# Cross attention: on the vector engine, the context splits of the third and fourth group placed behind the copies of transposed probabilities

## The chip, the cores and the metric

One core of one Trainium2 chip runs the whole program. The time is device time in microseconds of one launch, from several executions. The engines go by their profile names: PE (matrix), DVE (vector), ACT (scalar), POOL (GpSimd) and SP, which here only starts DMAs. They run their own instruction streams in order and wait for each other by semaphores.

## The reference, cut to what matters

Six layers run one behind the other on 8 x 64 rows of 512 numbers. Layers A (the first) and D (the fourth) are cross attentions of these rows to a context of 8 x 1601 rows. The two differ in the scores: A takes their magnitude, D adds a bias.

```python
def _L0_xattn_ref(q, k, v, Wq, bq, Wk, bk, Wv, bv, Wo, bo):     # k = v = ctx_1024
    qh, kh, vh = (proj(q, Wq, bq), proj(k, Wk, bk), proj(v, Wv, bv))
    scores = jnp.abs(jnp.einsum('bhsd,bhtd->bhst', qh, kh) / math.sqrt(D_K))
    attn = jax.nn.softmax(scores, axis=-1)
    out = jnp.einsum('bhst,bhtd->bhsd', attn, vh)
    concat = out.transpose(0, 2, 1, 3).reshape(B, S, D_MODEL)
    return concat @ Wo.T + bo
...
# _L1_xattn_ref: no abs; logits = logits + attn_bias; the same softmax, values and output
...
x = x + _L0_xattn_ref(_layernorm(x, axis=-1), ctx_1024, ctx_1024, ...)
...
x = x + _L1_xattn_ref(_layernorm(x, axis=-1), ctx_1024, fside_SxS2_0, ...)
```

## The kernel before

Each cross attention takes the 8 batches one by one (b = 0 to 7), and in a batch the 16 heads in four groups (g = 0 to 3; "the third and fourth group" are g = 2 and g = 3). `batches` writes batch 0 out, runs batches 1 to 6 as a loop and writes batch 7 out; `more` is true for all but the last.

The context of a batch comes in four quarters of 402 rows. Keys and values are made with three matmuls each from a high and a low part: ACT rounds a raw quarter to its high part (`split_ctx` of `cross_scalar`, line 301), and DVE takes the difference as its low part (`split_ctx` of `cross_vector`, line 641, semaphore `ctx_lo`). "Split c" below is DVE's of quarter c. The splits of the next batch are done during groups 2 and 3 of the current one. PE's key units of the next batch's first group, k16 to k19, each wait for the split of their quarter: k16 for split 0, k19 for split 3. SP reloads a raw quarter once its split is done (line 263).

Within a group PE makes scores, ACT (in A) writes their magnitudes, DVE takes maxima (line 670; in D line 668 adds the bias and takes the maxima in one go), ACT the exponentials (line 345), and DVE normalises (lines 681 and 683) in two halves, j = 0 and 1. Then PE transposes each half (line 539): T0 for j = 0 and T1 for j = 1. Each is eight transposes into two banks of PSUM that ACT empties (line 352), and five into two further banks that DVE empties with a pair of copies (lines 690 and 692, semaphore `probsT_out_dve`). T1 uses the same banks, so its five last transposes wait for DVE's pair for T0. Between T0 and T1 stands half a key unit, and behind T1 a whole one: k15 in group 2, k19 in group 3. PE's order at this place:

```python
def probsT(b, g, j):                       # PE
    pe.wait_ge(s["probs_ready"], 2 * G + (j + 1))
    for half in range(2):
        if j:
            pe.wait_ge(s["probsT_out_act" if half == 0 else "probsT_out_dve"], ...)
...
keys(b, k + 2, half=0); probsT(b, g, 0); keys(b, k + 2, half=1); probsT(b, g, 1); keys(b, k + 3)   # g = 1, 2
keys(b, 18, half=0);    probsT(b, 3, 0); keys(b, 18, half=1);    probsT(b, 3, 1); keys(b, 19)      # g = 3
```

The order of all work is written out by hand, engine by engine; no scheduler changes it.

Of the kernel before, what the change touches and what calls it, by code (L numbers as in the profile page):

```python
# [68 lines left out]
def build(nc, a, out):  # L69

    top = ExitStack()
    with top:
# [551 lines left out]
        def cross_vector(dve, m):  # L624
# [12 lines left out]
            def split_ctx(b, c):  # L637

                dve.wait_ge(s["ctx_hi"], b * 4 + (c + 1))
                cols_ = slice(c * TQ, (c + 1) * TQ)  # L640
                dve.tensor_tensor(m.lo[:, :, cols_], m.raw[:, c], m.hi[:, :, cols_].bitcast(F32),  # L641
                                  ALU.subtract).then_inc(s["ctx_lo"], 1)

            def scores(b, g, at, pairs=(0, 1)):

                G = b * NG + g
                for j in pairs:
                    done = {"a": j, 2: 2 + j, 3: 4 + j}[at]
                    if m.biased:
                        dve.wait_ge(s["score_full"], G * 6 + (done + 1))  # L650
                    else:
                        dve.wait_ge(s["score_abs"], G * 6 + ({"a": j, 2: 2 + 2 * j, 3: 3 + 2 * j}[at] + 1))
                    if m.biased:
                        settle(dve)
                    z = S_BANK + 2 * j
                    if at == "a":
                        dst = m.p[:, j, 0:2 * TQ].rearrange("p (c t) -> p c t", c=2)
                        src, mx = PB[:, z:z + 2, 0:TQ], m.mx[:, j, 0:1]
                        t0, n = 0, 2 * TQ
                    else:  # L660
                        t0, n = at * TQ, TQ if at == 2 else TLAST
                        dst = m.p[:, j, t0:t0 + n]
                        src, mx = PB[:, z + at % 2, 0:n], m.mx[:, j, at - 1:at]
                    if m.biased:
                        side = m.bias[:, t0:t0 + n]
                        if at == "a":
                            side = side.rearrange("p (c t) -> p c t", c=2)
                        ins = dve.tensor_tensor_reduce(dst, src, side, 1.0, NEG, ALU.add, ALU.max, mx)  # L668
                    else:
                        ins = dve.tensor_reduce(mx, m.p[:, j, t0:t0 + n], AX.X, ALU.max)  # L670
                    ins.then_inc(s["score_out"], 1)

            def negmax(b, g, j):
                G = b * NG + g
                dve.wait_ge(s["score_out"], G * 6 + (4 + 2 * j))
                dve.tensor_reduce(m.nm[:, j:j + 1], m.mx[:, j, :], AX.X, ALU.max, negate=True).then_inc(s["max_neg"], 1)

            def normalise(b, g, j):
                G = b * NG + g
                dve.wait_ge(s["exp_done"], 2 * G + (j + 1))  # L680
                dve.reciprocal(m.rec[:, j:j + 1], m.sum[:, j:j + 1]).then_inc(s["recip_done"], 1)
                dve.wait_ge(s["recip_done"], 2 * G + (j + 1))
                dve.tensor_scalar(m.p[:, j, 0:T], m.p[:, j, 0:T], m.rec[:, j:j + 1], None, ALU.mult)\
                   .then_inc(s["probs_ready"], 1)

            def probsT(b, g, j):

                G = b * NG + g
                dve.wait_ge(s["probsT_full"], G * 4 + (2 * j + 2))
                dve.tensor_copy(m.pT[:, HALF:TC - 1, j * P:(j + 1) * P],  # L690
                                PB[:, S_BANK + 2, :].rearrange("p (c n) -> p c n", c=4)).then_inc(s["probsT_out_dve"], 1)
                dve.tensor_copy(m.pT[0:TL, TC - 1, j * P:(j + 1) * P], PB[0:TL, S_BANK + 3, 0:P])\
                   .then_inc(s["probsT_out_dve"], 1)
# [11 lines left out]
            def batch(b, prev, more):  # L705
                for g in range(NG):
                    G = b * NG + g
                    if not isinstance(b, int) or G:
                        dve.wait_ge(s["probsT_full"], G * 4)
                    scores(b, g, "a")  # L710
                    if g == 3 and more:
                        split_ctx(b + 1, 2)
                    for j in range(2):
                        scores(b, g, 2, (j,))
                        scores(b, g, 3, (j,))
                        negmax(b, g, j)
                    normalise(b, g, 0)
                    normalise(b, g, 1)
                    if g == 2 and more:
                        split_ctx(b + 1, 0)  # L720
                    if g == 3 and more:
                        split_ctx(b + 1, 3)
                    probsT(b, g, 0)
                    if g < 3 or more:
                        probsT(b, g, 1)
                    if g == 2 and more:
                        split_ctx(b + 1, 1)

            batches(dve, batch)
            probsT(B, -1, 1)  # L730
            residual(dve, m.layer, s["x_biased"], s["y_full"], OUT_BANK)
# [1877 lines left out]
```

## Time and profile before

| | us |
|---|---|
| median of 3 runs | 3023.85 |
| lowest, highest | 3019.28, 3027.33 |
| the profiled execution, its own time | 3023.15 |
| its span in the profile | 3021.3 |
| PE busy (share of the span) | 2747.1 (91%) |
| DVE busy | 1513.4 (50%) |
| ACT busy | 1409.3 (47%) |

The profile is of one execution. The chain of waits goes back from the last instruction and tells which engine held up the end. The timeline lists instructions in order of time; a bracket at a row's end is the time that the engine sat idle just before, and what ended it.

### The profile page before, as it was taken

What the parts mean: (1) busy time and instruction counts of PE and PEld (TensorE: products, weight loads), DVE (VectorE), ACT (ScalarE), POOL (GpSimd) and SP (SyncE); (2) the same over time, 40 slices, a digit from 0 to 9 for tenths busy, and PEclk for the clock granted to TensorE, in tenths of its full rate; (3) what the DMA queues carried; (4) which work ended last, traced back from release to release, by engine and by line L of the source; (5) the groups of instructions that cost most, each with busy time, mean ns of one, the idle gap of its engine ahead of it and who ended that gap; (6) DMA issues with size and microseconds to landing.
All of it is one profiled execution on the core that took longest, in us unless ns stands there. A gap on an engine that the chain in (4) does not pass through costs nothing.

```text
span 3021.3 us, 46275 instructions
## 1 busy us (share of the span) xinstructions
PE 2747.1 (91%) x18830; PEld 2066.5 (68%) x18830; DVE 1513.4 (50%) x2199; ACT 1409.3 (47%) x1949; POOL 313.6 (10%) x220
## 2 busy tenths in 40 slices
PE   7999999999997878999999999998977787699996
PEld 5787787787775565788788888875422233588885
DVE  4423423532535553352354245234689926488887
ACT  4545644644643231343354344333444325377774
POOL 1000000000000000000000000000088720200001
PEclk9999999999998989999999999999978899699998
DMA  4101101100002030310011011002000040499996
GB/s 148 44 2 45 45 1 44 45 23 23 15 1 106 1 114 25 119 45 12 34 45 34 12 45 45 1 15 76 15 28 0 0 162 3 182 354 358 353 360 208
DMA packets 72837, 240.67 MB, mean 80 GB/s; under 512 B 9624, under 2 KB 10264, under 8 KB 62528
## 3 DMA queue, kind: packets, MB, share of 16 engines
q1 hardware_dynamic: 71376, 233.78, 21.7%
q0 software_dynamic: 1280, 4.20, 0.4%
q8 instruction: 149, 2.44, 0.3%
q14 instruction: 32, 0.26, 0.0%
HBM read 225.83 MB, written 12.12 MB: 79 GB/s over the span
## 4 chain that ended last, share of the span: by engine, by line
PE 74%; DVE 12%; ACT 5%; issue 5%; DMA 2%; POOL 1%; DVEq 0%; SPq 0%; ACTq 0%; POOLq 0%
PE banks L496 19%; PE banks L484 15%; PE banks L2169 5%; PE banks L2193 5%; PE banks L504 5%; PE banks L539 5%; DVE banks L1688 3%; PE banks L864 2%; PE banks L554 2%; PE banks L1138 2%; DVE E_weighed L1697 1%; DVE A_ctx_lo L641 1%; PE banks L442 1%; PE banks L1181 1%; PE banks L1540 1%
## 5 line engine op out<-in xcount | busy, mean ns | idle before, releaser
L670 DVE TENSOR_REDUCE A_maxima<-A_probs 128x1 f32<-128x402 f32 (+1 forms) x192 | 128.5, 704 | 418.3 <-ACT A_probs L333 416.6
L668 DVE CUSTOM_DVE_ANT_0 D_probs<-banks,D_score_bias 128x402 f32<-128x402 f32 (+1 forms) x192 | 131.5, 713 | 384.3 <-PE banks L504 298.3
L2326 DVE TENSOR_TENSOR F_w_lo<-F_raw,F_w_hi 128x2048 fp32r<-128x2048 f32 x120 | 272.2, 2290 | 63.9 <-ACT F_w_hi L1989 62.1
L1989 ACT ACTIVATE F_w_hi<-F_raw 128x2048 fp32r<-128x2048 f32 x120 | 227.0, 1919 | 25.9 <-PE banks L2113 16.7
L1600 PE MATMUL banks<-E_weighed,ident 128*128 128x512 f32 x256 | 148.5, 735 | 64.4 <-POOL E_weighed L1450 51.3
L484 PE MATMUL banks<-A_ctx_hi,A_wk_hi 128*128 128x402 f32 x512 | 191.4, 374 | 1.2 <-DVE A_queriesT L700 1.2
L484 PE MATMUL banks<-D_ctx_hi,D_wk_hi 128*128 128x402 f32 x512 | 189.9, 371 | 0.0
L484 PE MATMUL banks<-A_ctx_hi,A_wk_lo 128*128 128x402 f32 x512 | 178.6, 349 | 0.0
L484 PE MATMUL banks<-A_ctx_lo,A_wk_hi 128*128 128x402 f32 x512 | 177.7, 347 | 0.0
L484 PE MATMUL banks<-D_ctx_hi,D_wk_lo 128*128 128x402 f32 x512 | 177.5, 347 | 0.0
L484 PE MATMUL banks<-D_ctx_lo,D_wk_hi 128*128 128x402 f32 x512 | 176.4, 345 | 0.0
L315 ACT ACTIVATE D_values<-banks 128x512 f32<-128x512 f32 (+1 forms) x104 | 62.1, 597 | 225.9 <-PE banks L496 225.9
L496 PE MATMUL banks<-D_wv_hi,D_ctx_hi 128*128 128x512 f32 (+1 forms) x416 | 166.3, 400 | 0.0
L496 PE MATMUL banks<-A_wv_hi,A_ctx_hi 128*128 128x512 f32 (+1 forms) x416 | 166.3, 400 | 0.0
L315 ACT ACTIVATE A_values<-banks 128x512 f32<-128x512 f32 (+1 forms) x104 | 62.1, 597 | 222.9 <-PE banks L496 222.9
L1600 PEld LDWEIGHTS banks<-E_weighed,ident 128*128 128x128 f32 x256 | 57.2, 234 | 156.4 <-POOL E_weighed L1450 65.3
L496 PE MATMUL banks<-A_wv_hi,A_ctx_lo 128*128 128x512 f32 (+1 forms) x416 | 164.0, 394 | 0.0
L496 PE MATMUL banks<-D_wv_hi,D_ctx_lo 128*128 128x512 f32 (+1 forms) x416 | 164.0, 394 | 0.0
L496 PE MATMUL banks<-A_wv_lo,A_ctx_hi 128*128 128x512 f32 (+1 forms) x416 | 163.9, 394 | 0.0
L496 PE MATMUL banks<-D_wv_lo,D_ctx_hi 128*128 128x512 f32 (+1 forms) x416 | 163.9, 394 | 0.0
L308 ACT ACTIVATE D_keysT<-banks,D_biases 128x402 f32<-128x402 f32 x128 | 75.7, 591 | 181.4 <-PE banks L484 181.4
L1458 POOL TENSOR_TENSOR E_drives<-E_w_in_x,E_B_and_C 128x1024 f32<-128x1024 f32 x64 | 148.3, 2349 | 95.9 <-DVE E_B_and_C L1647 95.9
(434 smaller groups left out, 6164.9 us busy)
## 6 DMA issues: line engine op xcount, KB each, us to landing
F_raw<-in_F_w_dram SPq DMA_DIRECT2D x120, 1024.0 KB, 6.0
A_ctx_raw<-in_ctx_dram SPq DMA_DIRECT2D x32, 804.0 KB, 4.3
D_ctx_raw<-in_ctx_dram SPq DMA_DIRECT2D x32, 804.0 KB, 4.4
C_w_raw<-in_C_w_qkv_dram SPq DMA_DIRECT2D x4, 1536.0 KB, 7.2
slot_rows_in<-F_tok SPq DMA_DIRECT2D x1, 3840.0 KB, 20.1
F_rows_in<-slot_rows_in SPq DMA_DIRECT2D x15, 256.0 KB, 5.3
slot_rows_out<-F_rows_out SPq DMA_DIRECT2D x14, 256.0 KB, 5.6
F_w_in<-in_F_w_in_dram SPq DMA_DIRECT2D x1, 3072.0 KB, 9.8
```

The source lines that it names most:

```text
L484: last = pe.matmul(PB[:, z, 0:TQ], m.wk[w][:, k, g * P:(g + 1) * P], x[:, k, c * TQ:(c + 1) * TQ], start=(k == 0 and w == 0 and x is m.hi) ...
L496: last = pe.matmul(PB[0:r, z, :], x[:, k, c * P:c * P + r], m.wv[w][:, k, :], start=(n == 0), stop=(n == 3 * KC - 1))
L504: return pe.matmul(PB[:, S_BANK + 2 * j + c % 2, 0:TQ], m.qblk[r, g, :], m.kT[r, c * TQ:(c + 1) * TQ], start=True, stop=True)
L539: last = pe.transpose(PB[0:r, z, c % 4 * P:(c % 4 + 1) * P], m.p[:, j, c * P:c * P + r], ident[:])
L668: ins = dve.tensor_tensor_reduce(dst, src, side, 1.0, NEG, ALU.add, ALU.max, mx)
L670: ins = dve.tensor_reduce(mx, m.p[:, j, t0:t0 + n], AX.X, ALU.max)
L1458: pool.tensor_tensor(m.dr[:, q % NB], at(m.du, c).unsqueeze(1).to_broadcast([P, SU, N]), m.bc[:, q * SU:(q + 1) * SU, :], ALU.mult).then_i ...
L1600: last = pe.matmul(PB[:, par, :], ident[:], m.wh[:, q % NB, j, :], start=False, stop=(q == NU - 1 and j == SU - 1))
L1989: act.activation(m.whi[j][:, n % 2, :], m.raw[j][:, n % 2, :], ACT.Copy).then_inc(s[f"w{j + 1}_hi"], 1)
L2169: last = pe.matmul(PB[:, U_BANK, :], m.xg[i % 2][x][:, k, :], w[0][:, n % 2, k * FB * P:(k + 1) * FB * P], start=False, stop=(k == KC - 1 ...
L2193: last = pe.matmul(PB[:, Y_BANK, :], m.h[x][:, n % 2, c * P:(c + 1) * P], w[1][:, n % 2, c * D:(c + 1) * D], start=(q == 0 and c == 0 and ...
L2326: dve.tensor_tensor(m.wlo[j][:, n % 2, :], m.raw[j][:, n % 2, :], m.whi[j][:, n % 2, :].bitcast(F32), ALU.subtract).then_inc(s[f"w{j + 1}_ ...
```

## The change

In `batch` of `cross_vector` the splits 0 (in group 2) and 3 (in group 3) of the next batch change their place behind the two normalisations. Split 0 goes behind both pairs of copies, directly ahead of split 1. Split 3 goes behind the first pair only. Both layers use this code, seven batches of each.

```diff
                     normalise(b, g, 0)
                     normalise(b, g, 1)
-                    if g == 2 and more:
-                        split_ctx(b + 1, 0)
+                    probsT(b, g, 0)
                     if g == 3 and more:
                         split_ctx(b + 1, 3)
-                    probsT(b, g, 0)
                     if g < 3 or more:
                         probsT(b, g, 1)
                     if g == 2 and more:
+                        split_ctx(b + 1, 0)
                         split_ctx(b + 1, 1)
```

DVE in layer A, batch 0, group 2, as one piece of the difference (L683 is the second normalisation, L641 a split, L690 and L692 a pair of copies):

```order
 L683 TENSOR_SCALAR A_probs<-A_probs,A_recip 128x1601 [waits A_recip_done]
-L641 TENSOR_TENSOR A_ctx_lo<-A_ctx_raw,A_ctx_hi 128x4x402 [waits A_ctx_hi]
-L690 COPY A_probs<-banks 128x4x128 [waits A_probsT_full]
-L692 COPY A_probs<-banks 65x128
-L690 COPY A_probs<-banks 128x4x128 [waits A_probsT_full]
-L692 COPY A_probs<-banks 65x128
-L641 TENSOR_TENSOR A_ctx_lo<-A_ctx_raw,A_ctx_hi 128x4x402 [waits A_ctx_hi]
+L690 COPY A_probs<-banks 128x4x128 [waits A_probsT_full]
+L692 COPY A_probs<-banks 65x128
+L690 COPY A_probs<-banks 128x4x128 [waits A_probsT_full]
+L692 COPY A_probs<-banks 65x128
+L641 TENSOR_TENSOR A_ctx_lo<-A_ctx_raw,A_ctx_hi 128x4x402 [waits A_ctx_hi] x2
```

The first of two splits moved over both pairs, so that the two now stand in a row ahead of group 3's maxima.

DVE in layer A, batch 0, group 3, as the next piece of the difference:

```order
 L683 TENSOR_SCALAR A_probs<-A_probs,A_recip 128x1601 [waits A_recip_done]
+L690 COPY A_probs<-banks 128x4x128 [waits A_probsT_full]
+L692 COPY A_probs<-banks 65x128
 L641 TENSOR_TENSOR A_ctx_lo<-A_ctx_raw,A_ctx_hi 128x4x402 [waits A_ctx_hi]
-L690 COPY A_probs<-banks 128x4x128 [waits A_probsT_full]
-L692 COPY A_probs<-banks 65x128
 L690 COPY A_probs<-banks 128x4x128 [waits A_probsT_full]
 L692 COPY A_probs<-banks 65x128
```

The first pair moved ahead of the split, and the second stayed behind it. The loop's body and layer D are moved alike; the other engines' streams stay as they were.

## Rows read from the trace of the kernel before

**Rows 1.** Page, chain that ended last: share of the span by engine.

```profile
PE 74%; DVE 12%; ACT 5%; issue 5%; DMA 2%; POOL 1%; DVEq 0%; SPq 0%; ACTq 0%; POOLq 0%
```

**Rows 2.** Chain in order of time, values blocks of A: start us, us, what.

```profile
277.68 30.59 PE banks L496 x132
...
387.16 30.59 PE banks L496 x132
495.31 30.59 PE banks L496 x132
605.04 30.57 PE banks L496 x132
```

**Rows 3.** Waits of PE, whole span: us in total, times, longest us.

```profile
PE banks L539 <- DVE A_probs L692: 17.2, 14, 1.4
...
PE banks L539 <- DVE D_probs L692: 10.1, 7, 1.4
```

**Rows 4.** Timeline of PE, A batch 2, groups 1 and 2: start us, us, instruction.

```profile
325.82 1.58 PE L539 MATMUL banks<-ident,A_probs 128*128 128x128 f32 x13
327.16 0.43 PE L484 MATMUL banks<-A_ctx_hi,A_wk_hi 128*128 128x402 f32 x1
...
342.96 1.04 PE L539 MATMUL banks<-ident,A_probs 128*128 128x128 f32 x8
345.02 0.77 PE L539 MATMUL banks<-ident,A_probs 128*128 128x128 f32 x5 [1.02 <-DVE A_probs L692]
345.54 0.43 PE L484 MATMUL banks<-A_ctx_hi,A_wk_hi 128*128 128x402 f32 x1
...
349.49 0.45 PE L484 MATMUL banks<-A_ctx_hi,A_wk_hi 128*128 128x402 f32 x1
```

**Rows 5.** Timeline of DVE, A batch 2, end of group 2.

```profile
342.34 1.83 DVE L641 TENSOR_TENSOR A_ctx_lo<-A_ctx_raw,A_ctx_hi 128x1608 fp32r<-128x1608 f32 x1
344.09 0.68 DVE L690 COPY A_probs<-banks 128x512 f32<-128x512 f32 x1
...
345.82 0.69 DVE L690 COPY A_probs<-banks 128x512 f32<-128x512 f32 x1 [0.86 <-PE banks L539]
...
346.63 1.82 DVE L641 TENSOR_TENSOR A_ctx_lo<-A_ctx_raw,A_ctx_hi 128x1608 fp32r<-128x1608 f32 x1
350.83 1.89 DVE L670 TENSOR_REDUCE A_maxima<-A_probs 128x1 f32<-128x804 f32 x2 [2.39 <-ACT A_probs L333]
```

**Rows 6.** Timeline of PE, A batch 2, T1 of group 3.

```profile
362.24 1.09 PE L539 MATMUL banks<-ident,A_probs 128*128 128x128 f32 x8 [0.81 <-DVE A_probs L683]
364.77 1.33 PE L539 MATMUL banks<-ident,A_probs 128*128 128x128 f32 x5 [1.44 <-DVE A_probs L692]
```

**Rows 7.** Stretches behind T1's gap, group 3; granted clock: third number from the end.

```profile
364.60:369.00 4.40, 4.23 (x18) 3.95 (x18) 0.99 (x3) 0.00 (x0) 0.00 (x0) 0.65 0.56 187
474.10:478.50 4.40, 4.25 (x25) 3.33 (x25) 0.98 (x3) 0.59 (x1) 0.00 (x0) 1.00 0.54 187
692.00:696.40 4.40, 4.30 (x17) 4.11 (x17) 0.93 (x3) 0.00 (x0) 0.00 (x0) 0.62 0.55 187
1449.70:1454.10 4.40, 4.29 (x25) 3.33 (x25) 0.94 (x3) 0.59 (x1) 0.00 (x0) 1.00 0.57 187
```

**Rows 8.** Timeline of PE, D batch 1, T1 of groups 2 and 3.

```profile
1430.02 1.82 PE L539 MATMUL banks<-ident,D_probs 128*128 128x128 f32 x13
1431.60 0.44 PE L484 MATMUL banks<-D_ctx_hi,D_wk_hi 128*128 128x402 f32 x1
...
1449.82 0.77 PE L539 MATMUL banks<-ident,D_probs 128*128 128x128 f32 x5 [1.44 <-DVE D_probs L692]
1450.34 0.43 PE L484 MATMUL banks<-D_ctx_hi,D_wk_hi 128*128 128x402 f32 x1
```

**Rows 9.** Timeline of DVE, D batch 1, group 3.

```profile
1435.81 1.00 DVE L668 CUSTOM_DVE_ANT_0 D_probs<-banks,D_score_bias 128x804 f32<-128x804 f32 x1 [0.39 <-PE banks L504]
...
1446.17 1.06 DVE L683 TENSOR_SCALAR D_probs<-D_probs,D_recip 128x1601 f32<-128x1601 f32 x1
```

## Prediction

> **What bounds the kernel now.** I read the chain of waits first: 74% of the span lies on PE, 12% on DVE [rows 1]. The two cross attentions are the long stages that the edit touches, and the start of the values block in each batch gives their period: layer A needs 109.48 us in one batch, 108.15 in the next and 109.73 in the one after [rows 2], so PE paces them with something extra in some batches. The table of PE's waits then names the place: the transposes of line 539 sat idle on DVE's second copy, line 692, for 17.2 us in 14 waits in A and 10.1 us in 7 waits in D [rows 3]. Seven batches of each layer have context splits, so that is two stalls a batch in A and one in D. The timelines show them: in group 2 of A the eight first transposes of T1 are followed by a gap of 1.02 us before the other five [rows 4]; in group 3 the gap is 1.44 us, and another 0.81 us lies ahead of T1, on DVE's normalisation [rows 6]; in D group 3 has the 1.44 us too [rows 8]. DVE's own timeline shows why: behind the normalisation stands a split (342.34, 1.83 us), and the copy that PE waits for starts only at 344.09 [rows 5]. Its data, the thirteen transposes of T0, had been in the banks since before the split began.
>
> **Group 2, layer A.** The split of quarter 0 leaves the place ahead of the copies and goes behind both. The copies of T0 start at 342.34 instead of 344.09; a pair of copies holds DVE for 0.81 us (345.82 to 346.63) [rows 5], so the banks are free by about 343.2, while PE wants them only after the eight transposes that began at 342.96. The wait is gone whole. Without a wait T1 takes 1.34 us from its first transpose to the next key unit (325.82 to 327.16, group 1); with it 2.58 (342.96 to 345.54) [rows 4]. Gain 1.24 us of PE time a batch.
>
> What is late next? k15 starts at 344.30, and the copy of T1 follows 0.28 us behind k15's start (345.54 to 345.82) [rows 4, 5], at 344.58. The split of quarter 0 then starts at 345.39, that of quarter 1 after 1.75 us (a split's distance to the next instruction, 342.34 to 344.09), at 347.14, and DVE is free at 348.89. Its next work, the maxima of group 3, came at 350.83 because of ACT, which waits for PE there, and now comes 1.24 earlier, at 349.59 [rows 5]: 0.70 us to spare. PE's k16, which reads quarter 0's low part, started at 349.49 [rows 4] and would start at 348.25; that split ends at 347.2, so 1.0 us is to spare. The chain of group 3 (scores, ACT's magnitudes, maxima, exponentials, normalisation) starts from PE and moves with it. SP's reload of the raw quarter waits for the split as well; it now goes out about 3 us later, for data that are used a batch (108 us) later. POOL's query blocks wait for PE's scores alone. Both cost nothing.
>
> **Group 3, both layers.** Here the edit only swaps the split of quarter 3 with the copy of T0. DVE does a split and a pair of copies behind the normalisation in either order, and the block ends at the same time. Before, PE had five transposes behind the end of that block and then k19 (1449.82 to 1450.34: 0.52 us) [rows 8]. Now the five transposes run under the split, but k19 reads quarter 3's low part, so k19 takes over the wait on the same end. PE gains the five transposes, 0.52 us, less a few hundredths for a weight load that now follows the wait: I take 0.50. The stall itself stays: T1 starts at 362.24 in A [rows 6], is done 1.34 later at 363.6, and k19 starts about where the five transposes did, 364.77, so some 1.2 us of idle PE remain, under another name. The copy of T1 now comes behind the split, some 1 us later against k19's start; nobody wants its banks before k19 is through.
>
> **Group 2, layer D.** Here the stall was small: T1 and the way to k15 take 1.58 us (1430.02 to 1431.60) against 1.34, so 0.24 is freed [rows 4, 8]. It is not kept. By the steps above DVE copies T1 at 1431.64, splits at 1432.45 and 1434.20 and is free at 1435.95, while its scores of group 3 started at 1435.81 and PE alone would now allow 1435.57 [rows 9]. In D DVE reads the scores out of the banks itself and so has no ACT step as cover. Group 3's chain comes out 0.14 us later than before (bounds: 0.30 if each split counts with its 1.83, nothing if they overlap more), and with it the normalisation (1446.17) [rows 9] and the block behind which k19 waits. D gains 0.50 - 0.14 = 0.36 a batch, between 0.2 and 0.5.
>
> **The sum.** A: 7 x (1.24 + 0.50) = 12.2 us. D: 7 x 0.36 = 2.5 us. Together 14.7, between 12 and 16. The profiled execution took 3023.15 us (its span is 3021.3), so 3008.5; the median of the runs is 0.7 us above it, so 3009.0 is the forecast.
>
> **The clock.** In A, the stretch behind the 1.44 us gap of group 3 was granted 0.65 in the first disturbed batch and 0.62 in the last, 1.00 in the batch between them that I show; three of the seven are like that [rows 7]. Full speed there is the upper level of 2.4 GHz, and the low values mix it with 1.2. Such a batch takes 109.48 or 109.73 instead of 108.15 us, 1.33 and 1.58 more, 1.46 in the mean [rows 2]; with three of them about 4.4 us hang on it. What PE did before a fall: 0.81 idle, eight transposes, 1.44 idle [rows 6]. D, with the 1.44 alone, kept 1.00 [rows 7, 8]. After the change A has 0.81, thirteen transposes, 1.2: idle falls from 2.25 to 2.0, still nearer to the disturbed pattern than to D's. D gets about 0.4 (the 0.24 freed and the 0.14 late) and 1.2, which is 1.6 against 1.44. I leave the number of falls as it is, with one or two up or down.
>
> The Trainium skill, "TensorE: Matmul & The Clock Gate", section "A second HAM failure mode: psum-queue depth-cycling", says that an engine with short pauses between its groups of matmuls can swing between the clock levels. By that rule the stalls that change their name go on costing falls, and D could join in; the trace agrees for A and so far not for D (1.00).
>
> **Rivals.**
> (1) The falls of the clock go with the five transposes' gap: 14.7 + 4.4 = 19.1 us, so 3005 us. For it: less idle in the stretch, and more work in the middle of it. Against: 2.0 of 2.25 us stay. Chance 0.25.
> (2) Group 2's gain in A is lost in group 3: if DVE's two splits in a row made the maxima late, as they do in D, the 1.24 shrinks. It needs more than 0.70 us of delay against my steps, and with 1.2 us of it A keeps about 0.74 a batch: 14.7 - 7 x 0.5 = 11.2, so 3012 to 3013. Chance 0.12, as the rows give 0.7 us of room.
> (3) The other side: the two pauses in one stretch, 0.4 to 0.8 us and then 1.2 us in front of k19, bring the clock down in every batch of both layers. A fall costs 1.46, so 11 falls more than now are 16.1 us against a gain of 14.7: 3025 us, a little slower than before. It decides from ten more falls on, so only when D falls in nearly every batch. D's 1.44 us never did it in seven batches. Chance 0.04.
> (4) The edit does nothing, since another wait takes the copies' place at once (PE's first transposes of T1 wait for the other normalisation, which stays): 3022 to 3024. In group 2 of A T1 was not held up ahead of its first transpose [rows 4], so this speaks only for group 3. Chance 0.03.
> The forecast has the remaining 0.56.
>
> **How the numbers follow.** The forecast with its own bounds (12 to 16 us, a fall or two up or down, and the runs' scatter of a few us) covers 3005 to 3014. Rival (1) pulls the low end to 3002, rival (2) lies within; (3) and (4) stay outside. About 0.3%, or 9 us, is what a measurement of this kernel can tell from no change: faster means below 3014.8. The forecast, (1) and most of (2) lie there: 0.87; within 0.3%: 0.10, from (4), (3) and the tails; slower by over 0.3% would need more falls than (3): 0.03.
>
> **What would show it.** In group 2 of A no gap before T1's five last transposes, and a batch period of 106.4 us without a fall. In group 3 of both layers no gap on line 692, and instead a wait of some 1.2 us at k19 (line 484) on DVE's line 641, its start 0.5 us earlier behind the normalisation. In D the scores of group 3 back to back behind the split of quarter 1, 0.1 to 0.3 us later than PE allows, and a period shorter by about 0.36. Wrong if PE waits for ctx_lo at k16, if A's maxima of group 3 start straight behind the second split, or if D shows granted clocks below 1.00 in group 3.

## The result, and the profile after

| | before | after |
|---|---|---|
| median, us | 3021.86 (4 runs) | 2999.68 (4 runs) |
| lowest to highest, us | 3019.28 to 3027.33 | 2998.82 to 3002.30 |
| profiled execution's span, us | 3021.3 | 2997.5 |
| ratio after to before | | 0.9925, 95% interval 0.9912 to 0.9939 |

The change makes the kernel 22.2 us faster (0.75% by the ratio). 14.7 us were forecast, and the time lies 2.3 us below the range.

First the periods. In the chain in order of time the values blocks of the kernel before, first and last of each layer (start us, us, what):

```profile
61.21 30.59 PE banks L496 x132
...
822.80 30.59 PE banks L496 x132
1259.13 30.57 PE banks L496 x132
...
2000.38 30.59 PE banks L496 x132
```

and of the kernel after, the same and two of A's middle:

```profile
59.11 30.59 PE banks L496 x132
...
272.09 30.59 PE banks L496 x132
378.48 30.59 PE banks L496 x132
...
804.01 30.59 PE banks L496 x132
1238.30 30.59 PE banks L496 x132
...
1976.98 30.59 PE banks L496 x132
```

A batch of A now takes 106.39 us where it took 108.15 in an undisturbed and 109.48 or 109.73 in a disturbed batch [rows 2], and no batch is longer than the first with its 106.58. D's seven batches take 738.68 us, 105.53 each, where they took 741.25, 105.89 each. The span is 23.8 us shorter: 16.7 us in A's seven batches (761.59 to 744.90), 2.6 in D's (741.25 to 738.68), 2.1 ahead of A's first values block, 2.0 between A's last and D's first, and 0.4 behind D's last. The last three, 4.5 us together, are not the change's: in the repeats below the first values block of A starts at 59.24 us before and at 62.12 after, later with the change and not earlier.

The waits of PE no longer name line 692. In its place (us in total, times, longest us):

```profile
PE banks L484 <- DVE D_ctx_lo L641: 6.2, 7, 0.9
PE banks L484 <- DVE A_ctx_lo L641: 6.2, 7, 0.9
```

PE's timeline of A batch 2 answers to [rows 4, 6]: group 2's T1 and k15, then group 3's T1 and k19.

```profile
337.38 1.58 PE L539 MATMUL banks<-ident,A_probs 128*128 128x128 f32 x13
338.71 0.43 PE L484 MATMUL banks<-A_ctx_hi,A_wk_hi 128*128 128x402 f32 x1
...
355.39 1.64 PE L539 MATMUL banks<-ident,A_probs 128*128 128x128 f32 x13 [0.81 <-DVE A_probs L683]
357.92 0.45 PE L484 MATMUL banks<-A_ctx_hi,A_wk_hi 128*128 128x402 f32 x1 [0.89 <-DVE A_ctx_lo L641]
```

T1 runs its thirteen transposes in one piece in both groups. Group 3 keeps 0.81 us ahead of T1 and has 0.89 behind it, at k19. DVE's timeline of the same group 2 answers to [rows 5]:

```profile
336.76 0.68 DVE L690 COPY A_probs<-banks 128x512 f32<-128x512 f32 x1
...
339.80 3.56 DVE L641 TENSOR_TENSOR A_ctx_lo<-A_ctx_raw,A_ctx_hi 128x1608 fp32r<-128x1608 f32 x2
343.99 1.89 DVE L670 TENSOR_REDUCE A_maxima<-A_probs 128x1 f32<-128x804 f32 x2 [0.63 <-ACT A_probs L333]
```

The two splits stand in a row, and the maxima still wait for ACT, with 0.63 us to spare. In D there is no such room: DVE goes from the second split straight to the scores of group 3 (a row of DVE, no idle time noted), and k19 waits as in A (a row of PE).

```profile
1411.27 3.56 DVE L641 TENSOR_TENSOR D_ctx_lo<-D_ctx_raw,D_ctx_hi 128x1608 fp32r<-128x1608 f32 x2
1414.75 0.98 DVE L668 CUSTOM_DVE_ANT_0 D_probs<-banks,D_score_bias 128x804 f32<-128x804 f32 x1
```

```profile
1428.74 0.46 PE L484 MATMUL banks<-D_ctx_hi,D_wk_hi 128*128 128x402 f32 x1 [0.89 <-DVE D_ctx_lo L641]
```

The granted clock behind k19's gap (third number from the end, as in [rows 7]) is 1.00, the upper level of 2.4 GHz, in A and D:

```profile
357.90:362.30 4.40, 4.38 (x22) 3.26 (x23) 0.76 (x2) 0.93 (x2) 0.00 (x0) 1.00 0.57 187
...
1428.72:1433.12 4.40, 4.38 (x22) 3.25 (x23) 0.92 (x3) 0.60 (x1) 0.00 (x0) 1.00 0.58 191
```

### The profile page after: what moved, and what is told of

It is laid out like the page before. It is cut to its first block, busy times and chain, and to the rows that moved or that the text cites. A ratio compares the mean times of both kernels' runs of the same rounds, so it can differ in the third digit from the quotient of the medians.

```text
span 2997.5 us, 46275 instructions
## 1 busy us (share of the span) xinstructions
PE 2732.3 (91%) x18830; PEld 2059.3 (69%) x18830; DVE 1511.3 (50%) x2199; ACT 1409.8 (47%) x1949; POOL 314.5 (10%) x220
## 4 chain that ended last, share of the span: by engine, by line
PE 77%; DVE 11%; ACT 5%; issue 4%; DMA 2%; POOL 1%; DVEq 0%; SPq 0%; ACTq 0%; POOLq 0%
PE banks L496 19%; PE banks L484 17%; PE banks L504 6%; PE banks L2192 5%; PE banks L2168 5%; PE banks L539 5%; DVE banks L1687 3%; PE banks L554 2%; PE banks L863 2%; PE banks L1137 2%; DVE E_weighed L1696 1%; PE banks L442 1%; PE banks L1180 1%; PE banks L609 1%; PE banks L1608 1%
## 5 line engine op out<-in xcount | busy, mean ns | idle before, releaser
L1988 ACT ACTIVATE F_w_hi<-F_raw 128x2048 fp32r<-128x2048 f32 x120 | 226.4, 1918 | 20.9 <-PE banks L2112 16.7
```

Source lines behind the costliest of these rows:

```text
L1988: act.activation(m.whi[j][:, n % 2, :], m.raw[j][:, n % 2, :], ACT.Copy).then_inc(s[f"w{j + 1}_hi"], 1)
```

## The experiments

"Long batch" below means a period of A that a fall of the clock has lengthened by 1.3 to 1.6 us. In each such batch the stretch of 9.5 us behind T1 of group 3 was granted 0.82 or 0.83, in every other one of the seven, and in D, 1.00. "Idle" is the time in a bracket of the timeline.

### The two halves of the change, and both kernels again

Group 2 alone, against the kernel before:

```diff
-                    if g == 2 and more:
-                        split_ctx(b + 1, 0)
                     if g == 3 and more:
                         split_ctx(b + 1, 3)
                     probsT(b, g, 0)
...
                     if g == 2 and more:
+                        split_ctx(b + 1, 0)
                         split_ctx(b + 1, 1)
```

> Only group 2 is changed: split 0 goes behind both pairs of copies, split 3 stays ahead of them. Theory (each stall counts for itself, and the clock falls come from group 3's two gaps of 0.81 and 1.44 us together): layer A's batches take 108.15 - 1.24 = 106.9 us, two to four of the seven still 1.3 to 1.6 us more; layer D's take 105.9 + 0.14 = 106.0, since the maxima of group 3 come out late and nothing is won in group 3. Together -8.7 + 1.0 = -7.7 us. Rival (any of the three gaps in A is enough to keep the clock up once it is gone): no long batch in A, another 4.4 us less, -12 us. Rival (group 2 gives nothing): no change of A's 108.15.

Measured: 3014.36 us against 3022.19, ratio 0.9972 (0.9963 to 0.9982), 7.8 us less. Values blocks in A and D, and PE's wait in A's group 3:

```profile
276.13 30.59 PE banks L496 x132
384.50 30.59 PE banks L496 x132
491.40 30.59 PE banks L496 x132
...
1250.02 30.57 PE banks L496 x132
...
1992.24 30.59 PE banks L496 x132
```

```profile
PE banks L539 <- DVE A_probs L692: 10.1, 7, 1.4
```

A's undisturbed batch takes 106.90 us, 1.25 less, and three of the seven are long (the one from 276.13 takes 108.37); the 1.44 us gap of group 3 is still there, seven times. D takes 106.03 in the mean of its seven, 0.14 more than before. The theory holds for both layers, to 0.03 us a batch.

Group 3 alone, against the kernel before:

```diff
                     if g == 2 and more:
                         split_ctx(b + 1, 0)
+                    probsT(b, g, 0)
                     if g == 3 and more:
                         split_ctx(b + 1, 3)
-                    probsT(b, g, 0)
```

> Only group 3 is changed: split 3 goes behind the first pair of copies, split 0 stays ahead of both. Theory (falls come from group 3's gaps): A's batches take 108.15 - 0.5 = 107.65 us, none of them longer; D's take 105.9 - 0.5 = 105.4, a little less than with the whole change (105.53), as its scores of group 3 are not late. Together -3.5 - 4.4 - 3.5 = -11.4 us. Rival (the forecast as it was: the falls stay, since the idle time hardly shrinks): two to four long batches in A, -7 us.

Measured: 3011.73 us against 3022.19, ratio 0.9965 (0.9953 to 0.9978), 10.5 us less.

```profile
274.61 30.59 PE banks L496 x132
382.24 30.59 PE banks L496 x132
...
1670.33 30.59 PE banks L496 x132
1775.70 30.59 PE banks L496 x132
```

A takes 107.63 with no long batch, D 105.37. So group 3's half takes 0.5 us from each batch and, with it, all the falls, although the gap in group 2 stands as before. The forecast that the falls stay is refuted here, in one profile of seven batches.

The kernel before again, unchanged:

> The kernel before once more, for its count of long batches in A: by the theory two to four of seven again, each 1.3 to 1.6 us over 108.15, and D at 105.9 in all. If it shows none, the falls are no property of this kernel but of the run, and the 4.4 us of the comparison are scatter.

Measured: 3022.54 us. The granted clock (third number from the end) in A behind T1 of group 3, in batches 0 and 1, and the values blocks that bound the layers:

```profile
144.74:154.24 9.50, 8.06 (x46) 1.00 0.25 87
253.08:262.58 9.50, 8.06 (x37) 0.82 0.28 88
```

```profile
59.24 30.59 PE banks L496 x132
...
823.90 30.59 PE banks L496 x132
1256.00 30.57 PE banks L496 x132
...
1997.10 30.59 PE banks L496 x132
```

Five of seven batches are long here, three in the first profile: 8 of 14. The falls belong to the kernel, but their number changes from run to run. The first values block begins at 59.24 in place of 61.21, and from A's last to D's first are 432.1 us in place of 436.3: this is the scatter outside the stages that the change touches.

The kernel after again:

> The changed kernel once more: no long batch in A (106.4 us in all seven) and 105.53 in D, by the theory that the new gaps (0.81 and 0.89 us) no longer bring the clock down. The rival, that the first profile was lucky, expects one to three long batches.

Measured: 3003.32 us, no long batch:

```profile
62.12 30.59 PE banks L496 x132
...
807.02 30.59 PE banks L496 x132
1239.67 30.59 PE banks L496 x132
...
1978.32 30.59 PE banks L496 x132
```

A's seven batches take 744.90 us, as in the first profile. In 14 batches of two executions there is no fall. Against the kernel before of this pair, A's seven batches are 19.8 us shorter (764.66 to 744.90) and D's 2.4 (741.10 to 738.65): 22.2 us in the stages that the change touches, where the first pair of profiles had 19.3. Here the rest of the program is 3.0 us longer, so that the spans differ by 19.2.

### What brings the clock down

After the change A has 0.81 and 0.89 us of idle PE in group 3, before it had 0.81 and 1.44, and also other work between: thirteen transposes in place of eight. To part the two, the gap was made longer again by a maximum on DVE in layer A that writes a spare column which nothing reads (against the kernel after; the column's declaration is left out, here and below):

```diff
                     probsT(b, g, 0)
                     if g == 3 and more:
+                        if not m.biased:
+                            dve.tensor_reduce(m.spare[:], m.wk[1][:, 0, 0:402].bitcast(F32), AX.X, ALU.max)
                         split_ctx(b + 1, 3)
```

> The changed kernel with one maximum over 402 columns (about 0.52 us) more on DVE ahead of split 3, in layer A only. It makes k19's gap 0.89 + 0.52 = 1.4 us, so that A's group 3 has the same two gaps as before the change (0.81 and 1.44), but with all thirteen transposes between them and not eight. Theory (the idle time of the stretch decides over the clock): long batches come back, one to five of seven, each 1.3 to 1.6 us over 106.4 + 0.5 = 106.9; together 3.6 + 1.5 to 7 us above the changed kernel. Rival (the work between the gaps decides, eight transposes or thirteen): 106.9 in all seven batches, 3.6 us above the changed kernel.

Measured: 3005.73 us. A's k19:

```profile
361.13 0.45 PE L485 MATMUL banks<-A_ctx_hi,A_wk_hi 128*128 128x402 f32 x1 [1.37 <-DVE A_ctx_lo L642]
```

0.81 and 1.37 are 2.18 us of idle, and A's batches take 106.87 us with none long. The theory that was put ahead, that the idle time decides, misses; its rival holds. As 2.18 is a little less than the 2.25 of before, a longer maximum was put in its place:

```diff
-                            dve.tensor_reduce(m.spare[:], m.wk[1][:, 0, 0:402].bitcast(F32), AX.X, ALU.max)
+                            dve.tensor_reduce(m.spare[:], m.wk[1][:, 0, 0:512].bitcast(F32), AX.X, ALU.max)
```

> As the padded kernel, with the extra maximum over 512 columns in place of 402 (about 0.64 us), again in layer A only: k19's gap becomes about 1.5 us, so that group 3 has 0.81 + 1.5 = 2.3 us of idle, more than the 2.25 of the kernel before, with thirteen transposes between the gaps in place of eight. Theory (the work between the gaps counts beside the idle time): no long batch, or one, A at 107.0 us, about 4.5 us above the changed kernel. Rival (the sum of the idle time alone decides, and 2.18 us was just under the point): two to five long batches, each 1.3 to 1.6 us over 107.0, 7 to 12 us above it.

Measured: 3007.11 us. T1 of group 3, the gap behind it, and two values blocks of A:

```profile
358.32 1.64 PE L540 MATMUL banks<-ident,A_probs 128*128 128x128 f32 x13 [0.81 <-DVE A_probs L684]
...
361.44 0.46 PE L485 MATMUL banks<-A_ctx_hi,A_wk_hi 128*128 128x402 f32 x1 [1.48 <-DVE A_ctx_lo L642]
```

```profile
275.02 30.59 PE banks L497 x132
382.01 30.59 PE banks L497 x132
```

2.29 us of idle, more than before the change, and again no long batch (106.99, first batch 107.20). And the shorter one once more:

> The padded kernel with 402 columns once more, for its count of long batches: none again by the theory that the work between the gaps counts; one or more if the first profile had none by chance.

Measured: 3002.44 us, no long batch. So with thirteen transposes between gaps of 2.18 to 2.30 us in sum, 0 of 21 batches fell; with eight between gaps of 2.25, 11 of 21 (8 in the two profiles of before, 3 with group 2 alone). Nor is it chance by place: batches 2, 4 and 5 fell in all three profiles with eight, batches 0 and 3 in none, and with thirteen all seven places stayed up three times.

The sum of the idle time alone does not decide. From T1's first transpose to k19 both kinds do the same thirteen transposes in nearly the same time, 3.05 us (2.53 in [rows 6] and 0.52 for the last five in [rows 8]) and 3.12 (358.32 to 361.44). What differs is the place of the second gap: with five of the transposes behind it, or none. Whether the work between the gaps counts or the work behind the second is not parted by these runs. Group 2's gap is not needed for it: with group 2 alone changed that gap is gone, as in the padded kernels, and three batches fall.

That the length of the gap plays a part too shows with two maxima in place of the one (against the kernel after, only the added lines):

```diff
+                            for h in range(2):
+                                dve.tensor_reduce(m.spare[:, h:h + 1], m.wk[1][:, h, 0:402].bitcast(F32), AX.X, ALU.max)
```

> The same with two such maxima, so that k19's gap in A is 0.89 + 1.04 = 1.9 us. Theory (idle time decides): long batches in most of the seven, each 1.3 to 1.6 us over 107.4; 7.3 + 5 to 10 us above the changed kernel. Rival (the work between the gaps decides): 107.4 in all, 7.3 us above it.

Measured: 3015.38 us against 3022.97. A's k19, and the granted clock behind it in batch 1:

```profile
362.38 0.46 PE L485 MATMUL banks<-A_ctx_hi,A_wk_hi 128*128 128x402 f32 x1 [1.85 <-DVE A_ctx_lo L642]
```

```profile
252.16:261.66 9.50, 8.22 (x34) 0.82 0.27 88
```

Three of seven batches are long again (108.9 us, where an undisturbed one takes 107.36), with 0.81 and 1.85 us. Neither theory of that expectation was whole: with all thirteen transposes ahead of it, a longer second gap brings the clock down again.

### The stall that is left

k19 waits for split 3, and DVE waits 2.28 us between the two normalisations of group 3 for ACT's second exponential. The split fits there (against the kernel after):

```diff
                     normalise(b, g, 0)
+                    if g == 3 and more:
+                        split_ctx(b + 1, 3)
                     normalise(b, g, 1)
                     probsT(b, g, 0)
-                    if g == 3 and more:
-                        split_ctx(b + 1, 3)
```

> The changed kernel with split 3 between the two normalisations of group 3, where DVE waits 2.28 us for ACT's second exponential. Theory (k19's 0.89 us gap is DVE's split and nothing else): the gap goes in both layers, the second normalisation comes some 0.2 us late, so A's batches take 105.7 and D's 104.8 us: 9 to 10 us below the changed kernel, with no falls. Rival (k19 is held by something else, or the late normalisation costs what is won): A at 106.2 or more, under 2 us in all.

Measured: 2985.38 us against 3022.97, ratio 0.9881 (0.9865 to 0.9898).

```profile
480.76 30.59 PE banks L496 x132
586.12 30.59 PE banks L496 x132
...
1751.86 30.59 PE banks L496 x132
1856.35 30.59 PE banks L496 x132
```

A takes 105.36 and D 104.49, both 1.0 us less than after the change and 0.3 less than expected. The gap at k19 is gone and was that split alone; the gap ahead of T1 in A grew from 0.81 to 0.94 us only. D's timeline shows where the 0.3 come from: from T1's start to k19's PE now takes 1.40 us in place of 2.53, so the wait was worth 1.13 us of PE time and not the 0.89 that the profile notes as idle, and T1 comes 0.12 us later. The gap that is left ahead of T1 comes from ACT, which does its part of split 3 ahead of the second exponential. In the next kernel ACT's part stands at an earlier place, and DVE's split 0 between the two pairs of copies (against the last kernel; first ACT, then DVE):

```diff
                 magnitudes(b, 3, "a")
                 if more:
+                    split_ctx(b + 1, 3)
                     keys(b, 16)
...
                     keys(b, 17)
-                    split_ctx(b + 1, 3)
                 exp(b, 3, 1)
...
                     probsT(b, g, 0)
+                    if g == 2 and more:
+                        split_ctx(b + 1, 0)
                     if g < 3 or more:
                         probsT(b, g, 1)
                     if g == 2 and more:
-                        split_ctx(b + 1, 0)
                         split_ctx(b + 1, 1)
```

> The same, with ACT's part of split 3 moved from ahead of the second exponential to behind the first magnitudes of group 3, and DVE's split 0 between the two pairs of copies in group 2. Theory (the 0.81 us ahead of T1 is ACT's split in front of the exponential, and D's scores of group 3 are late by DVE's two splits in a row): no gap in group 3 in either layer; A's batches take 106.4 - 0.74 - 0.89 = 104.8 and D's 105.53 - 0.89 - 0.14 = 104.5 us, 18 us below the changed kernel. Rival (the magnitudes that now stand behind ACT's split come late, and with them the first normalisation): A keeps a gap ahead of T0 or T1 and wins under 1 us a batch, 6 to 13 us in all.

Measured: 2978.28 us against 3022.97, ratio 0.9858 (0.9842 to 0.9875).

```profile
351.27 1.64 PE L539 MATMUL banks<-ident,A_probs 128*128 128x128 f32 x13 [0.18 <-DVE A_probs L683]
```

```profile
477.78 30.59 PE banks L496 x132
582.39 30.59 PE banks L496 x132
...
1537.46 30.59 PE banks L496 x132
1641.31 30.59 PE banks L496 x132
```

A takes 104.61, about as expected; D takes 103.85, 0.65 less than expected. D's timelines show where, against the kernel after: T1 of group 3 to the next scores takes 3.71 us in place of 4.94, T0 to T1 2.51 in place of 2.77, and the second scores of group 3 to the products with the values 3.95 in place of 4.14, together 1.68. The expectation had 0.89, the profile's idle time, for the first, and 0.14 for the other two. This version beats both kernels: 44.7 us (1.4%) below before, and by the medians some 21 us below the change.

## Why the prediction was right or wrong

- **What bounds the kernel** was read rightly: PE paces both cross attentions, and line 692 was what it waited for. It waits for it nowhere now.
- **Group 2, A.** Forecast 1.24 us a batch; alone it gave 1.25. T1 to k15 takes 1.33 us (337.38 to 338.71), and DVE has 0.63 us to spare ahead of the maxima, where 0.70 was worked out. PE's k16 did not wait (no bracket at 342.64).
- **Group 3.** Forecast 0.50 a batch; alone it gave 0.52 in A (108.15 to 107.63) and 0.52 in D; the few hundredths taken off for a weight load did not show. k19 took over the wait, as said: it starts 2.53 us behind T1 (355.39 to 357.92), 1.19 over T1's 1.34, where some 1.2 were forecast.
- **Group 2, D.** The 0.24 us are lost, as forecast, and the scores come late by what was worked out: they start 5.91 us behind T1 (1408.84 in the trace, 1414.75 above), forecast 5.93. Alone it costs 0.14, as forecast. D's whole gain is 0.37 a batch, forecast 0.36. The pause ahead of D's T1, put at 0.4 in the paragraph on the clock, is 0.26 (T0 to T1 2.77 us in group 3, 2.51 in group 2).
- **The sum without the clock** holds: A 1.76 us a batch (108.15 to 106.39), so 12.3 us, and D 2.6; together 14.9 against 14.7. (3008.5 and 0.7 make 3009.2 and not 3009.0; nothing hangs on it.)
- **The clock** is the step that failed: a term that the sum put at nothing. The prediction put it: "idle falls from 2.25 to 2.0, still nearer to the disturbed pattern than to D's [...] I leave the number of falls as it is". All falls went: none in 14 batches, where the kernel before had 8 in 14. Three things were wrong in that step. It compared unlike lengths: 0.81 and 1.44 are the profile's idle times, measured from the modelled end of the last matmul (T1's row ends 1.64 us after its start, though the next instruction can start after 1.34), while its 1.2 was counted from those 1.34 to k19's start. In the profile's measure the new gap is 0.89 and the sum 1.70, so idle falls by 0.55 and not by 0.25. It weighed the falls by the sum of the idle time; with 2.29 us and thirteen transposes between the gaps no batch fell, with 2.25 and eight about half did. And it took three falls from one profile as the price, where a second had five; at 1.46 us each that is 4.4 or 7.3 us.
- **The result put together.** 14.9 us and 4.4 to 7.3 us for three to five falls make 19.3 to 22.2, and the two pairs of profiles show just these 19.3 and 22.2 in the layers' batches. 22.2 were measured, with an interval of 18.4 to 26.6 from the ratio's ends. The rest of the program differs between the kernels by 4.5 us for the change in one pair and by 3.0 against it in the other, so that the 22.2 agree to a fraction of a us is luck; the two halves alone add up to 18.3. Rival (1), to which 0.25 was given, is the case that came about. Its 3005 us was some 5 too high: 2.0 because the median of before, 3023.85 with three runs, is 3021.86 with four, and 3.1 because 22.2 came out and not 19.1. How much of these 3.1 are further falls and how much is scatter stays open, since only two executions of each kernel have a profile.
- **The other rivals** did not come about: A's maxima still waited for ACT (2), D kept a clock of 1.00 (3), and no wait took the whole gain (4).
- **The page that was weighed.** The Trainium skill, "TensorE: Matmul & The Clock Gate", section "A second HAM failure mode: psum-queue depth-cycling", tells of a kernel whose short pauses between groups of matmuls make the clock swing. A before the change agrees, with 8 falls in 14 batches. After it two short pauses are left in group 3 of each batch, 0.81 and 0.89 us, and the granted clock behind them stays at 1.00.

## What to carry to other kernels

On an engine that works in order, put what frees a buffer for the bounding engine ahead of work that has time; then follow the moved work to its own reader, which may take the wait over (here k19, 0.89 us), and look for the place where its engine idles anyway (between the normalisations, 1.0 us a batch more). Where the clock already falls at a stall, price the falls as a case with its own count from several profiles, and compare gaps only in one and the same measure: the profile's 0.89 us of idle at k19 was worth 1.13 to 1.23 us of PE time when it went.

## What the runs showed of the hardware that was not expected

In layer A two gaps of idle PE, 0.81 and 1.44 us with eight transposes between them and five behind, brought the granted clock down in 11 of 21 batches: batches 2, 4 and 5 fell in all three profiles, 1 and 6 in one, 0 and 3 in none. With all thirteen transposes between them, gaps of 0.81 and 1.37 to 1.49 us did so in 0 of 21, and of 0.81 and 1.85 in 3 of 7. In layer D a gap of 1.44 us without the other one did so in 0 of 21. What exactly the chip looks at there stays open.
